# A causal attention loop in two slices of queries for every group of heads, with a third fewer maxima ahead of its first exponential

### What does this kernel compute?

```python
x = x + 0.5 * ffn(layernorm(x))                 # two layers of local attention and gated MLP
x = x + attn(layernorm(x))                      # the change is in here
x = x + 0.5 * ffn(layernorm(x))

def attn(x):                                    # T = 2048, C = 128, H = 16 heads of D = 8
    q, k, v = jnp.split(x @ W_attn + b_attn, 3, axis=-1)
    q, k = rope(split_heads(q)), rope(split_heads(k))
    attn = jnp.einsum('bhqd,bhkd->bhqk', q, k) / sqrt(D)
    attn = jnp.where(causal_mask, attn, finfo.min)
    y = jnp.einsum('bhqk,bhkd->bhqd', softmax(attn), v)
    return y.transpose(0, 2, 1, 3).reshape(B, T, C) @ W_proj + b_proj
```

### What does the change do?

Every group now runs the steps of the old last group: 15 key tiles of 256 queries, then 16 of 128, with one exponential for all four heads in each step, 124 steps in all; the paths for whole rows go. The maxima of a group are finished in two portions, one for each slice, and its queries are turned twice. Ahead of the first exponential are the 32 units of group 0's first slice and 6 more, 38 in place of 54. The turns of keys stand behind other units in a quarter, and the first turned queries stand between the early units. Warm-up products: 2 in place of 3 ahead of each early unit, 4 in place of 10 behind them, 3 behind each of the first three steps. The maxima in the loop are laid out by an estimate of each step's length (1.7 for a step of 256 queries, 1 for one of 128), with all of a slice's maxima due four such units ahead of it; a score room is waited for as before, and from the step after the last maximum there are three rooms.

```diff
-PARTS_OF = [(j, h, part) for part in GO for j in range(OWN) for h in HEADS_BY_SIDE]
-MAX_BASE = [len(PARTS_OF) * n for n in range(NG + 1)]
-LAST_GROUP = NG - 1
-WHOLE = [(n, kt, 0, QW) for n in range(LAST_GROUP) for kt in range(KEY_TILES)]
-CUT = P * (OWN - 1)
-FIRST_SLICE = [(LAST_GROUP, kt, 0, CUT) for kt in range(OWN0 + OWN - 1)]
-SLICED = FIRST_SLICE + [(LAST_GROUP, kt, CUT, QW) for kt in range(KEY_TILES)]
-KEY_STEPS = WHOLE + SLICED
-GROUP_STEPS = [KEY_TILES * (n + 1) for n in range(LAST_GROUP)] + [len(KEY_STEPS)]
-SLICE_MAX = MAX_BASE[LAST_GROUP] + (OWN - 1) * HG * (NT // 4)
-MAX_ENDS = MAX_BASE[1:LAST_GROUP + 1] + [SLICE_MAX, MAX_BASE[NG]]
-QUERY_ROWS = [(n, 0, OWN) for n in range(LAST_GROUP)] + [(LAST_GROUP, 0, OWN - 1), (LAST_GROUP, OWN - 1, OWN)]
-LATER_PARTS = [(j, h, part) for j in range(OWN) for part in range(NT // 4) for h in HEADS_BY_SIDE]
-MAX_UNITS = [(n, *unit) for n in range(NG) for unit in (LATER_PARTS if n else PARTS_OF)]
+FIRST_ROWS = OWN - 1
+CUT = P * FIRST_ROWS
+SLICES = ((0, FIRST_ROWS), (FIRST_ROWS, OWN))
+MAX_UNITS = [(0, j, h, part) for rows in SLICES for part in GO for j in range(*rows) for h in HEADS_BY_SIDE]
+MAX_UNITS += [(n, j, h, part) for n in range(1, NG) for j in range(OWN) for part in range(NT // 4)
+              for h in HEADS_BY_SIDE]
+MAX_OF = OWN * HG * (NT // 4)
+MAX_ENDS = [MAX_OF * n + HG * (NT // 4) * last for n in range(NG) for first, last in SLICES]
+FIRST_MAX = MAX_ENDS[0]
+QUERY_ROWS = [(n, *rows) for n in range(NG) for rows in SLICES]
+GROUP = [(kt, 0, CUT) for kt in range(OWN0 + FIRST_ROWS)] + [(kt, CUT, QW) for kt in range(KEY_TILES)]
+STEPS = [(n, *step) for n in range(NG) for step in GROUP]
+SECOND = OWN0 + FIRST_ROWS
...
+TURN_BEHIND = (0, 2, 4, 5, 6)
 EARLY = PROLOGUE_BANKS
-PAIRS = len(WHOLE) // 2
-PAIRS_OF = KEY_TILES // 2
-GAPS = 6
-LOTS = {0: (0,) * 6, 2: (2, 0, 0, 0, 0, 0), 3: (2, 0, 0, 1, 0, 0), 4: (2, 0, 0, 2, 0, 0), 5: (2, 0, 1, 2, 0, 0),
-        6: (2, 0, 2, 0, 2, 0), 7: (2, 0, 2, 1, 2, 0), 8: (2, 0, 2, 2, 2, 0)}
-LAST_MAX_SLICE = 9
-WEIGHED_AT = {0: (2,), 1: (2,)} | {i: (3, 2) for i in range(3, len(SLICED), 2)}
-WEIGHED_AT[len(SLICED) - 1] = (2, 1)
-SLICE_JOBS = {3: ("acc", LAST_GROUP - 1), LAST_MAX_SLICE + 3: ("q", NG)}
+LEAD = 4
+JOBS = {4: "acc", SECOND - 3: "second", len(GROUP) - 3: "first"}
+JOB_CLEAR = 2
+JOB_UNITS = {"q": 4, "acc": 3}
+WEIGHED_AT = {0: (2,), 1: (2,), len(GROUP) - 1: (2,)} | {i: (3, 2) for i in range(3, len(GROUP) - 1, 2)}
+def job_at(step):
+    n, at = divmod(step, len(GROUP))
+    kind = JOBS.get(at)
+    if kind == "acc" and n:
+        return ("acc", n - 1)
+    if kind == "second":
+        return ("q", 2 * n + 1)
+    if kind == "first" and n + 1 < NG:
+        return ("q", 2 * n + 2)
+    return None
 def lay_out():
-    maxima, jobs = [], []
-    done = MAX_BASE[1] + EARLY
-    for d in range(PAIRS):
-        n, at = divmod(d, PAIRS_OF)
-        due = [(MAX_ENDS[m], PAIRS_OF * m - 2) for m in range(1, NG)]
-        due.append((MAX_ENDS[NG], PAIRS + (LAST_MAX_SLICE - 1) // 2))
-        new = done + max(-(-(end - done) // max(1, by - d)) for end, by in due if end > done)
-        job = None
-        if n >= 1 and at == 1:
-            job = ("acc", n - 1)
-        elif n + 1 < NG and at == PAIRS_OF - 1:
-            job = ("q", n + 1)
+    until = [0.0]
+    for n, kt, left, right in STEPS:
+        until.append(until[-1] + (1.0 if left else 1.7))
+    due = []
+    for m in range(1, len(MAX_ENDS)):
+        n, second = divmod(m, 2)
+        due.append((MAX_ENDS[m], until[len(GROUP) * n + (SECOND if second else 0) - LEAD]))
+    maxima, exact, done = [], float(FIRST_MAX + EARLY), FIRST_MAX + EARLY
+    for i in range(len(STEPS)):
+        rate = max([(end - exact) / max(1.0, by - until[i]) for end, by in due if end > exact], default=0)
+        exact = min(exact + rate * (until[i + 1] - until[i]), float(MAX_ENDS[-1]))
+        new = min(math.ceil(exact - 0.01), MAX_ENDS[-1])
         maxima.append(range(done, new))
-        jobs.append(job)
         done = new
-    slices = []
-    for i in range(len(SLICED)):
-        new = done if i % 2 else done + -(-(MAX_BASE[NG] - done) // max(1, (LAST_MAX_SLICE + 1 - i) // 2))
-        slices.append(range(done, new))
-        done = new
-    return maxima, jobs, slices
-def lots_of(d):
-    some, cut = MAX_AT[d], [0]
-    for lot in LOTS[len(some)]:
-        cut.append(cut[-1] + lot)
-    return [some[cut[q]:cut[q + 1]] for q in range(GAPS)]
-JOB_GAP = {"q": 0, "acc": 4}
-JOB_CLEAR = 3
-JOB_UNITS = {"q": 6, "acc": 4}
+    assert done == MAX_ENDS[-1]
+    return maxima
...
-            for unit in range(MAX_BASE[1], MAX_BASE[1] + EARLY):
+            for unit in range(FIRST_MAX, FIRST_MAX + EARLY):
                 unit_max(unit)
-            for d in range(PAIRS):
-                n, at = divmod(d, PAIRS_OF)
-                lots = lots_of(d)
-                for q in range(GAPS):
-                    for unit in lots[q]:
-                        unit_max(unit)
-                    if q == GAPS - 2 and n >= 1 and at == 0:
-                        take_out(n - 1)
-                if n >= 1 and at == 1:
-                    finish_out(n - 1)
-            for i in range(len(SLICED)):
-                for unit in SLICE_MAX_AT[i]:
+            for i in range(len(STEPS)):
+                for unit in MAX_AT[i]:
                     unit_max(unit)
-                if i == 1:
-                    take_out(LAST_GROUP - 1)
-                if SLICE_JOBS.get(i) == ("acc", LAST_GROUP - 1):
-                    finish_out(LAST_GROUP - 1)
+                if i > 1 and i % len(GROUP) == 1:
+                    take_out(i // len(GROUP) - 1)
+                if job_at(i) and job_at(i)[0] == "acc":
+                    finish_out(job_at(i)[1])
...
-            def exps(n, kt, pair):
-                step = KEY_TILES * n + kt
-                off = first_query(kt)
-                unit = 2 * step + pair
-                act.wait_ge(S["c_st"], unit + 1)
+            def exps(step):
+                n, kt, left, right = STEPS[step]
+                off = max(left, first_query(kt))
+                act.wait_ge(S["c_st"], step + 1)
                 past(act, S["c_pv"], step - 3)
-                room = 2 * SCORE_ROOM[unit]
-                nc.scalar.activation(pr[:, step % 4, 2 * pair:2 * pair + 2, off:],
-                                     ps[:, room:room + 2, off:QW], ACT.Exp,
-                                     scale=float(D2) ** -0.5).then_inc(S["c_exp"], 1)
-            def slice_exps(i):
-                n, kt, left, right = SLICED[i]
-                off = max(left, first_query(kt))
-                step, unit = len(WHOLE) + i, 2 * len(WHOLE) + i
-                act.wait_ge(S["c_st"], unit + 1)
-                past(act, S["c_pv"], step - 3)
-                room = 2 * SCORE_ROOM[unit]
+                room = 2 * SCORE_ROOM[step]
...
-            def score_pair(n, kt, pair, done):
-                unit = 2 * (KEY_TILES * n + kt) + pair
-                off = first_query(kt)
-                if SCORE_BEFORE[unit] is not None:
-                    pe.wait_ge(S["c_exp"], SCORE_BEFORE[unit] + 1)
-                elif unit < 2:
-                    pe.wait_ge(S["c_max"], MAX_BASE[1] + 2 * unit + 2)
+            def score(step, done):
+                n, kt, left, right = STEPS[step]
+                off = max(left, first_query(kt))
+                room = 2 * SCORE_ROOM[step]
+                if SCORE_BEFORE[step] is not None:
+                    pe.wait_ge(S["c_exp"], SCORE_BEFORE[step] + 1)
+                elif room < 4:
+                    pe.wait_ge(S["c_max"], FIRST_MAX + room + 2)
+                else:
+                    pe.wait_ge(S["c_max"], MAX_ENDS[-1])
                 if kt == 0:
-                    pe.wait_ge(S["c_q"], 2 * n + pair + 1)
-                sides = (done % 2, 1 - done % 2)
-                for a in sides:
-                    side = slice(P // 2 * a, P // 2 * (a + 1))
-                    mm = nc.tensor.matmul(ps[:, 2 * SCORE_ROOM[unit] + a, off:QW], kT[side, n, P * kt:P * (kt + 1)],
-                                          qT[side, n % 2, pair, off:], start=True, stop=True, skip_group_check=True)
-                for half in range(2 if kt >= OWN0 else 0):
-                    for a in sides:
-                        mm = add_mask(ps[:, 2 * SCORE_ROOM[unit] + a, off:off + P],
-                                      slice(P // 2 * a, P // 2 * (a + 1)), 1, half)
-                mm.then_inc(S["c_st"], 1)
-            def score_slice(i, done):
-                n, kt, left, right = SLICED[i]
-                unit = 2 * len(WHOLE) + i
-                off = max(left, first_query(kt))
-                room = 2 * SCORE_ROOM[unit]
-                if SCORE_BEFORE[unit] is not None:
-                    pe.wait_ge(S["c_exp"], SCORE_BEFORE[unit] + 1)
-                if kt == 0:
-                    pe.wait_ge(S["c_q"], 2 * (LAST_GROUP + 1 if left == 0 else NG + 1))
...
```

(145 more changed lines are left out.)

2 lines of the change are left out of this document (removed).

### What does the profiler show before the change?

The page is one execution under the profiler, slowest core; times in us unless marked ns, Lnnn a source line. Parts: engine busy times, 40 slices in busy tenths (PEclk is TensorE's granted clock), DMA queues, the critical chain, the costliest instruction groups (busy, mean ns, idle before and its releaser), DMA issues. The chain is left out here.

```text
span 694.2 us, 16395 instructions; the slowest of 8 cores (680.5 to 694.2 us)
## 1 busy us (share of the span) xinstructions
PE 649.8 (94%) x6113; PEld 442.1 (64%) x6113; DVE 494.4 (71%) x1122; ACT 469.9 (68%) x1265; POOL 219.9 (32%) x162
## 2 busy tenths in 40 slices
PE   3898999989999989999999999999999998998997
PEld 1335888876653368888766886545554556685675
DVE  2897688865648967887758689878877624843843
ACT  1878888977348889997844365455678894754652
POOL 0698266410528904442213462000000001610600
PEclk9999999999999999999999999979999999888887
DMA  5802333225010023332300410000000000231210
GB/s 118 234 0 62 93 91 89 85 78 186 1 31 0 1 81 96 90 90 79 96 3 1 109 51 1 1 1 1 1 1 1 2 2 1 62 95 30 64 33 11
DMA packets 27310, 36.02 MB, mean 52 GB/s; under 512 B 8456, under 2 KB 15712, under 8 KB 26592
## 3 DMA queue, kind: packets, MB, share of 16 engines
q1 hardware_dynamic: 27232, 34.98, 17.9%
HBM read 14.84 MB, written 0.20 MB: 22 GB/s over the span
## 5 line engine op out<-in xcount | busy, mean ns | idle before, releaser
L1980 DVE TENSOR_REDUCE c_mparts<-c_ps 128x1 f32<-128x512 f32 (+2 forms) x192 | 114.1, 651 | 29.4 <-PE c_ps L2241 18.1
L1148 ACT ACTIVATE sS<-ps,mx 128x128 f32<-128x128 f32 x304 | 106.9, 380 | 20.2 <-DVE mx L788 20.0
L601 POOL TENSOR_TENSOR ta<-qk,rc 128x1024 f32<-128x1024 f32 x32 | 75.6, 2362 | 107.9 <-DVE tb L435 91.3
L2112 ACT ACTIVATE c_ks<-c_ps 128x768 f32<-128x768 f32 (+2 forms) x96 | 70.0, 769 | 33.7 <-PE c_ps L2262 24.6
L788 DVE TENSOR_REDUCE mx<-ps 128x4 f32<-128x512 f32 x76 | 49.1, 686 | 46.2 <-PE ps L1352 46.2
L1277 PE MATMUL ps<-room,sS 128*128 128x512 f32 x128 | 62.8, 614 | 4.3 <-DMA qks<-in_k_scale 3.3
L1148 ACT ACTIVATION_READ_ACCUMULATOR sS<-ps,mx 128x1 f32 x304 | 66.6, 219 | 0.0
L2241 PE MATMUL c_ps<-c_kT,c_qmT 64*128 64x512 f32 (+2 forms) x192 | 56.4, 458 | 3.0 <-DVE c_mparts L1980 1.0
L2306 PE MATMUL c_ps<-c_ks,c_vv 128*32 128x384 f32 (+2 forms) x632 | 54.0, 432 | 0.4 <-ACT c_ks L2112 0.3
L539 POOL MEMSET v<- 128x512 f32 x2 | 1.2, 598 | 160.5 <-DVE y_tok L119 160.3
L464 ACT COPY pt<-ps 128x512 f32<-128x512 f32 x70 | 45.1, 645 | 9.9 <-PE ps L1371 8.0
(11 more groups left out here) (212 smaller groups left out, 1552.7 us busy)
## 6 DMA issues: line engine op xcount, KB each, us to landing
vs<-v SPq DMA_DIRECT2D x38, 256.0 KB, 2.3
ve<-v SPq DMA_DIRECT2D x76, 128.0 KB, 2.4
rc<-in_rope_cc SPq DMA_DIRECT2D x2, 1024.0 KB, 11.0
rs<-in_rope_s SPq DMA_DIRECT2D x2, 1024.0 KB, 13.7
room<-in_wqkv SPq DMA_DIRECT2D x2, 768.0 KB, 6.1
wqkv<-in_wqkv SPq DMA_DIRECT2D x2, 768.0 KB, 5.8
w<-in_w SPq DMA_DIRECT2D x4, 341.0 KB
x_tok<-in_x SPq DMA_DIRECT2D x4, 256.0 KB, 8.6
```

The costliest lines, as they stand in the source:

```text
L601: nc.gpsimd.tensor_tensor(by_head(ta[:, i % 2]), by_head(qk[:, i]), rc[:, i].rearrange("p z a d -> p z (a d)").rearrange("p z (o d) -> p z ...
L1148: nc.scalar.activation(prob[:, slot(i), s, :], ps[:, score_bank(i, z), j * P:(j + 1) * P], ACT.Exp, bias=mx[:, p, s:s + 1], accum_out=rsum ...
L1980: nc.vector.tensor_reduce(mparts[:, n % 2, HG * j + h, part:part + 1], ps[:, MAX_BANK[unit], 0:width], AX_X, ALU.max).then_inc(S["c_max"], 1)
L2112: nc.scalar.activation(pr[:, step % 4, 2 * pair:2 * pair + 2, off:], ps[:, room:room + 2, off:QW], ACT.Exp, scale=float(D2) ** -0.5).then_ ...
```

### How fast was the old version?

| | us |
|---|---|
| three timed runs, median (lowest to highest) | 695.01 (693.45 to 695.10) |
| profiled execution, its time | 695.97 |
| its span on the slowest core, core 5 | 694.2 |
| spans of cores 0 to 7 | 688.5, 690.4, 687.5, 681.8, 691.6, 694.2, 683.5, 680.5 |
| mean granted TensorE clock of cores 0 to 7 | 0.970, 0.972, 0.987, 0.998, 0.967, 0.961, 0.992, 0.998 |

### Faster or slower?

The edit cost 2.7% of the run time.

| | us |
|---|---|
| changed kernel, median of the timed runs | 711.98 |
| kernel before, timed beside it | 693.45 |
| ratio, 95% interval | 1.0271, [1.0237, 1.0305] |
| profiled execution: span of the slowest core (core 5) | 708.4 |
| spans of cores 0 to 7 | 706.8, 704.6, 705.0, 699.6, 707.6, 708.4, 705.5, 706.0 |

The change makes the kernel 2.7% slower. In some executions of either kernel the cores of one die show a lower granted clock and the time is longer (753.27 us in one of the changed kernel's five), and the ratios come from the others. The two kernels are compared stage by stage with two lengths, read for every core from the first and last start of a tile's instructions: "ahead" is from the first product of a maximum to the first product of scores, "loop" from there to the last weighing.

What follows compares the result with a forecast made beforehand. The prediction took VectorE to set the pace ahead of the first exponential and no engine to be full in the loop. It summed its terms to -2 to -8 us, centre -5, giving 690.0 us, range 682.5 to 697.5.

Steps and rivals of the forecast that it cites:

- The gain ahead of the loop: Ahead of the first exponential, where VectorE sets the pace: 16 maxima fewer, 11.0 us of reductions, counted as 9 us saved.
- The warm-up products ahead of the loop: Ahead of the loop: fewer warm-up products on TensorE, counted as 1 us saved.
- The sliced steps: Loop, groups 0 to 2: narrower weighing costs TensorE some 0.05 us a key tile over 48 tiles, +2.5 us.
- The 16 maxima in the loop: Loop: the 16 maxima moved in cost TensorE 0.31 us each, +5 us.
- Stalls at the closings: Loop: two closings of maxima for each group instead of one may stall TensorE, +1.5 us.
- The clock: Start of the loop, slowest core: an even chance of losing part of the granted-clock fall, counted as -1 us.
- The sum: Whole causal stage: the terms together given as -2 to -8 us, centre -5.
- The way to the other side: Loop: VectorE, with about 47 maxima a group, becomes the limit; 4 us more each group, 697 us; slower given 0.22.

### Why was the prediction wrong?

The forecast was 690 us, 0.5% to 0.7% faster; the kernel became 2.7% slower (711.98 against 693.45 us). Two lengths tell it: the stage ahead of the first exponential, from the first product of a maximum to the first product of scores, and the loop, from there to the last weighing. The main cause is that the 16 maxima that left the stage ahead gave nothing back there (35.4 us became 34.2, and those 1.2 us come with fewer warm-up products), while the loop got 18.7 us longer (127.1 to 145.8 us, best cores): about 10.5 us for running every group in sliced steps (measured at full clock and with VectorE relieved: it read 128 columns of each unit in the loop in place of up to 512), and about 8 us for the 16 maxima and the waits and falls of the clock.

- **The gain ahead of the loop (wrong, the step that decided it).** The prediction read that VectorE was busy 10.00 of 10 us there, took TensorE's 9.58 of 10 us in the same row for filling, and took 9 us off for 16 reductions fewer. Measured: nothing. The part with the turns of keys takes 28.1 us before and after, with 48 maxima and with 32. VectorE was full, but TensorE's sequence was just as long: a turn of keys, three warm-up products and the maxima in front take 1.34 us, two reductions 1.37. With one maximum in place of two, the slot stays 1.34 us, since two products on the two halves of the array take 0.50 us and one alone takes 0.50 or 0.49. The Trainium skill, page "TensorE: Matmul & The Clock Gate", section "Part 3: Packing small matmuls — row/col tiling", says that small products addressed to different tiles of the array run at the same time; the trace agrees with it by these two durations. The prediction had counted 6 us of TensorE for a quarter of this part; it takes 7.0, a quarter of 28.1. With all 48 units of the first group put back ahead of the loop and everything else as changed, the stage took 33.8 us against 34.2: 16 maxima more, and not a microsecond more. The warm-up products ahead of each turn are part of the slot (0.38 us of 1.34, from 426.85 to 427.23 us); no run took them out.
- **The warm-up products ahead of the loop (about right).** The prediction gave -1 us; the early units behind the turns went from 7.3 to 6.1 us.
- **The sliced steps (named, mis-sized, and for the wrong reason).** The prediction gave +2.5 us, 0.05 us for each key tile of narrower weighing; no run shows that price. With VectorE relieved and the same 138 maxima in the loop, whole rows took 116.1 us of loop and sliced steps 126.6: +10.5 us. Weighing is hardly in it (47.8 and 48.2 us of TensorE's time). It is scores and maxima, 5.5 us more in smaller lots (242 in place of 189), 29 warm-up products in place of 14 (2.7 us), and masks (1.4 us); some 2 us of all this are waits ahead of maxima. Weighing one step at a time, in more and smaller lots, made it worse (ratio to before 1.0429).
- **The 16 maxima in the loop (too dear for TensorE, too cheap with the waits).** The prediction gave +5 us, 0.31 us of TensorE for each. With VectorE relieved they cost 2.4 us (126.6 to 129.0). With its real load the least loops differ by 7.6 us (138.2 to 145.8), of which one to two are clock.
- **Stalls at the closings (seen, too small, and at another place).** The prediction gave +1.5 us at the closing of maxima. The trace shows the longest one at the start of a group: TensorE stands 1.71 us at a maximum for bank 7, which waits for the division of the finished group, which stands behind two reductions and a closing on VectorE. The Trainium skill, page "TensorE: Matmul & The Clock Gate", section "The mechanism", says that matrix products stay in program order; the trace agrees: weighing and scores stand behind that maximum, and ScalarE gets nothing for 4.8 us. All of TensorE's waits for VectorE in the loop come to 10.9 us on core 3, and 2.4 of them are for that division. Putting the division first shortened the loop from 145.8 us and more to 142.3 to 143.5 us on five cores.
- **The clock (wrong sign).** The prediction gave -1 us for an even chance of losing the fall at the start of the loop. That fall stayed on three cores (four had it before), and two or more new ones came inside the loop on all eight, behind the starts of groups 1 and 2; on core 3 the granted clock was 0.83 in three stretches of 10 us. By the estimate below they cost the least loop some 4.5 us. With the division first, one core kept full clock and its loop was 3.1 us shorter than the best with falls.
- **The sum (does not come out).** The prediction's terms, -10, +5, +2.5, +1.5 and -1, add up to -2 us, which would be 693 us; it gave -5 as the centre of "-2 to -8", and no term stands for the other 3.
- **The way to the other side (half right).** The prediction's rival was VectorE as the limit, four microseconds a group, 697 us. It had the direction. VectorE did not become the limit: it was idle 23.1 us in 120 ahead of its widest reductions. The limit is TensorE in its own order, with waits in it.

How the 18.7 us divide at VectorE's real load can be estimated from the granted clock. With the division first, the core with two stretches of 10 us at 0.83, 3.4 us of clock missing (the missing share times the stretch), took 3.1 us longer than the one at full clock, 0.9 us for each. Taken off at this rate, the changed kernel's least loop (core 7: 0.80, 0.86, 0.85 and 0.98, 5.1 us missing) would be about 141 us at full clock, and the loop with all 48 units ahead (core 4: 138.8 us with 0.96, 0.87 and 0.83, 3.4 us missing) about 135.5. By this estimate sliced steps cost some 8.5 us, the 16 maxima some 5.5, of which TensorE's own part is 2.4, and the clock some 4.5. What stays open is what makes the clock fall: with the division first, two cores of one run stood 1.02 us at the same maximum, and one kept its clock and the other did not. That the price of a fall is right rests on one core without any.

### What carries over to other kernels?

An engine that is full in a stage is not its limit until the second engine's sequence has been added up beside it: before work is counted as removed, write down the slot of each engine (here 1.37 and 1.34 us), and take off only the difference. When one engine serves two others in program order, count its lots and its warm-up products, not only its columns; the same columns in sliced steps, with more lots, more warm-up products and a few more waits, cost 9% of the loop here (10.5 of 116.1 us). Work moved out of a stage that does not shorten is paid for in full where it lands. And add up the terms of a forecast before giving its centre.

### What did the runs show of the hardware?

- A 64-row product of 512 columns takes 0.50 us from start to end alone, and two of them on the two halves of the array take 0.50 us together.
- Weighing products in more and smaller lots cost TensorE more time: 992 products took 48.2 us in 66 lots and 55.7 us in 118 lots, both at full clock.
- A group of weighing products for two steps of 256 queries takes 1.07 us at full clock and 1.93 us at the lower level. In the changed kernel the clock of core 3 fell after TensorE had stood in waits of 0.46 us (to 489.46) and 1.71 us (to 491.67); in the kernel before, where its weight loads waited for banks of maxima as much in sum (16.2 us against 14.1 us) but at most 1.0 us at a time, it stayed full in the loop. Total waits of core 3's weight loads for a bank of maxima, before and then after (total, times, longest):

```profile
PEld c_ps L2241 <- DVE c_mparts L1980: 16.2, 38, 1.0
```

```profile
PEld c_ps L2200 <- DVE c_mparts L1968: 14.1, 21, 1.5
PEld c_ps L2200 <- DVE y_tok L1959: 2.8, 2, 2.0
```

- A wait of that length does not always bring the fall. With one step's values weighed in every step, core 2 stood 1.70 us for the same division, and its clock stayed full there (1.00 granted from 490 to 500 us) and through the whole loop:

```profile
495.16 0.50 PE L2200 MATMUL c_ps<-c_kT,c_qmT 64*128 64x512 f32 x1 [1.70 <-DVE y_tok L1959]
```
